# A decoder block on eight Trainium2 cores: the raw cross-attention query taken straight from the gated retention output

## The chip, the cores and the metric

One Trainium2 chip, all 8 cores; each core works on one of the 8 sequences of the batch (256 tokens of width 128) with the same program and no exchange between cores. The time is device microseconds of the slowest core for one launch. Lower is better.

## What is computed

The reference is a decoder layer with a norm behind each of three parts. The parts that the change touches are the first and the start of the second:

```python
def _layernorm(x): return (x - mean(x)) / sqrt(var(x) + 1e-5)

# retention, 4 heads, 32 wide for q and k, 64 for v
q, k = rotary(x @ Wq.T, x @ Wk.T); v = x @ Wv.T
scores = (q @ k.T) * decay_mask
o = scores @ v
rms = rsqrt(mean(o * o) + EPS)                      # per head
o_g = o * rms * g_norm_w * silu(x @ Wg.T)
x1 = _layernorm(x + o_g @ Wo.T)

# cross-attention, 16 heads of 8, 64 context rows
q = x1 @ w_q.T; k = ctx @ w_k.T; v = ctx @ w_v.T
x2 = _layernorm(x1 + (softmax(q @ k.T * 8 ** -0.5) @ v) @ w_o.T)

# mixture of experts: gate, best 2 of 8, silu(x @ w_e + b_e), mix, combine
out = _layernorm(x2 + ffn(x2))
```

## The kernel before

The 256 tokens are two tiles of 128, j = 0 and 1. Nothing loops over memory: all inputs are loaded once at the start into packs, from two DMA queues (SyncE's and ScalarE's), and five engines work through instruction lists written out by hand; each wait names one semaphore and a count. An engine takes its list in order, so an instruction that waits holds all behind it. TensorE's products all go through one helper (L756), its transposes through others (L780, L806, L952, L968, L983); an fp32 product is two instructions of TensorE, an fp32 transpose one.

Retention. TensorE projects q and k, VectorE applies the rotary factors, TensorE transposes (`rot_T`), forms the scores per head (`ret_scores`), VectorE multiplies by the decay (`decayed`), and `ret_out(j, n)` gives the heads' outputs in PSUM. Tile 1 also gets the contribution of tile 0 through a state matrix (`state_ps`, `state_bd`). ScalarE squares the output (`square`, L394), VectorE sums the squares (`sums_eps`, L582), GpSimd raises to the power -1/2 (`power`, L305), ScalarE takes Silu of the gate projection (`gate_out`, L398), VectorE multiplies (`gated` L587, `scaled` L592), giving `og`. TensorE transposes it (`g_T`, L806), ScalarE copies it to SBUF (`g_out`, L402, tile ogT).

The output weight is centred over its rows so that the projected sum has mean zero (VectorE's sum L577, GpSimd's mean and subtraction L329, L331) and scaled by the norm weight (VectorE L598), giving `w_ret`. The sum x + o_g Wo is made in two layouts: tokens on partitions (`ret_proj`, in sum1_ps) and features on partitions (`ret_proj_T`, in s1T_ps); `residual_1` adds the centred x to both. The second layout is copied to SBUF (s1T, VectorE L629 for tile 0, ScalarE L424 for tile 1) and then multiplied by the query weight (`query_proj`), copied again (`query`, L632 and L428), and `x_scores(j)` forms raw scores whose maxima per head VectorE takes (`head_max`, L625, two instructions a tile).

The rate of the first norm comes from sum1_ps: statistics, moments, variance (L520, L526, L531), GpSimd's power, a diagonal of the rate (L344). The query of tile 0 is scaled by the rate through a row of the rate spread by TensorE (`rate_row`, ScalarE L432, GpSimd L351); that of tile 1 by a product with the diagonal (`query_tok`, `scaled_query`, ScalarE L436). Then, for each tile, `x_scores_T(j)` forms scores with keys on partitions, `max_T(j)` transposes and scales the maxima, they are copied (maxT_sb, ScalarE L440, VectorE L647), `less_max(j)` subtracts them inside PSUM, ScalarE takes four exponentials (L445), and `av_strips(j, half)` multiplies by the values. `av_T`, `att_T`, `x_proj` lead to the second norm and the experts.

TensorE's order around the change: scores(0), rot_T(1), key, state, scores(1), ret_out(0), gate projection 0, state part and ret_out(1), gate projection 1, value, residual_1(0), g_T(0), residual_1(1), two keep-warm products, ret_proj_T(0), g_T(1), ret_proj(0), query_proj(0), ret_proj(1), ret_proj_T(1), x_scores(0), rate row, query_proj(1), query_tok, x_scores(1), scaled_query, x_scores_T(0), max_T(0), less_max(0), max_T(1), av_strips(0, 0), x_scores_T(1), less_max(1), av_strips(0, 1), av_T(0, 0), av_strips(1, 0), av_T(0, 1), residual_2(0), av_strips(1, 1). ScalarE's second table of functions, for the exponentials, is loaded at L452, after both g_out.

Of the kernel before, what the change touches and what calls it, by code (L numbers as in the profile page):

```python
# [40 lines left out]
centred centred_kept query query_kept stats1 moments1 var1_eps rate1 rate_diag rate_rows rate_rows_kept scaled_0 scaled_1 scaled_1_kept tokens_kept  # L41
# [8 lines left out]
LOADS = "x_loaded w_qk_loaded rope_loaded w_v_loaded w_g_loaded query_loaded out_w_loaded mid_loaded ffn_loaded bias_loaded bias_placed".split()  # L50

ONCE = """
warm_made ident_made centre_made consts_made causal_made decay_made eps_placed w_ret_sums w_ret_mean w_ret_centred v_zeros v_ones out_w_scaled ffn_w_hi ffn_w_lo ident_r_made pick_made max_zeros
# [11 lines left out]
    out_w=(("w_ret_o", 2 * D), ("norm_w", 1)),  # L65
    mid=(("w_xv", D), ("w_xo", D), ("iota_e", E)),
# [4 lines left out]
def post_ln_decoder(nc, a, out):  # L71
    ctx = ExitStack()
    with ctx:  # L73
# [24 lines left out]
        w_ret_o, norm_w, iota_e = pair("w_ret_o"), part["norm_w"], part["iota_e"]  # L98
# [4 lines left out]
        w_ret_mean = sb("w_ret_mean", [P, 2])  # L103
        w_ret_c = sb("w_ret_c", [P, 2, D])
        w_ret = sb("w_ret", [P, 2, D])
        pick = sb("pick", [P, GROUP, XK], F32R)
# [33 lines left out]
        s1T = sb("s1T", [D, T])  # L140
        query = sb("query", [D, T + P])
        query_s = sb("query_s", [D, T])
        rate_rows = sb("rate_rows_sb", [D, P])
# [73 lines left out]
        def s1T_ps(j):  # L217
            return bank[:, S1T[j], 256:256 + P]

        def rate_rows_ps():  # L220
            return bank[:, RATE_ROWS, 384:384 + P]

        def query_tok_ps():
            return bank[:, QUERY[1], 384:384 + D]

        def scaled_ps():
            return bank[:, SCALED, 256:256 + P]
# [57 lines left out]
        def _(pool):  # L285
# [52 lines left out]
            power(ssq_eps[:, 1, :], rms[:, 1, :], s["rms_eps"], s["rms_rate"], 2)  # L338
# [37 lines left out]
        def _(act):  # L376
# [3 lines left out]
            act.dma_start(part["out_w"][:, :], a["out_w"]).then_inc(s["out_w_loaded"], 16)  # L380
# [373 lines left out]
        def _(pe):  # L754
# [371 lines left out]
```

## Time and profile before

| | |
|---|---|
| median of 3 runs | 46.05 us (45.24 to 46.08) |
| the profiled execution | 44.73 us |
| its span, slowest core (7) | 42.9 us, the other cores 42.2 to 42.7 |
| granted TensorE clock | 1.000 on core 7, 0.993 or more on all |
| busy share of the span | TensorE 82%, weight load 61%, VectorE 53%, GpSimd 45%, ScalarE 43% |
| one VectorE product or sum of squares over 256 columns | 0.42 us |
| one of VectorE's maxima (128x512 to 128x8) | 0.69 us |
| "out_w", "mid" issued on ScalarE's queue | 2.20, 2.68; landed 7.3 and 7.9 us later |

The span runs from the first to the last instruction, the execution's own time is 1.8 us more. Busy shares average over stages with different limits, so the stage around the change is read from the chain of waits and the timeline.

### The profile page before, as it was taken

To read this page: it belongs to the slowest core of one execution; us is meant where nothing else is said; L and a number is where in the kernel's file an instruction comes from. 1 tells how busy PE (TensorE), PEld (TensorE's weight loads), DVE (VectorE), ACT (ScalarE), POOL (GpSimd) and SP (SyncE) were. 2 spreads that over 40 slices of the span, in tenths; PEclk is the share of its full clock that TensorE was granted. 3 is DMA by queue.
4 is the path that set the end of the run, shared out by engine and by line. 5 is a ranking of instruction groups with operands and counts; after the bars stand their busy time and mean duration, and the time that the engine had idled before them with its cause. 6 is when DMAs were issued, how large, how long until landed. Compare 5 with 4: busy or idle time off the path is not lost.

```text
span 42.9 us, 853 instructions; the slowest of 8 cores (42.2 to 42.9 us)
## 1 busy us (share of the span) xinstructions
PE 35.1 (82%) x284; PEld 26.4 (61%) x284; DVE 22.9 (53%) x88; ACT 18.6 (43%) x50; POOL 19.1 (45%) x44
## 2 busy tenths in 40 slices
PE   0999995999999899977956989989589999995000
PEld 0773864468997799554744745646179889882000
DVE  0000079488766756784872227285658989910600
ACT  0009103740618419741228382539325899147000
POOL 4997733013499900889999300005500049003600
PEclk9999999999999999999999999999999999999999
DMA  0269689750000100000000000000000000000021
GB/s 0 8 225 359 115 84 211 278 222 35 0 0 0 19 0 4 0 0 0 0 0 8 0 0 0 15 0 0 0 0 0 0 0 0 0 0 0 0 77 53
DMA packets 2020, 1.84 MB, mean 43 GB/s; under 512 B 736, under 2 KB 1888, under 8 KB 2016
## 3 DMA queue, kind: packets, MB, share of 16 engines
q1 hardware_dynamic: 1296, 1.13, 9.3%
q10 hardware_dynamic: 720, 0.66, 6.6%
q8 instruction: 2, 0.03, 0.3%
q14 instruction: 2, 0.02, 0.1%
HBM read 1.65 MB, written 0.13 MB: 41 GB/s over the span
## 4 chain that ended last, share of the span: by engine, by line
PE 68%; DVE 7%; ACT 6%; issue 6%; POOL 4%; POOLq 1%; DVEq 0%
PE bank L756 62%; POOL ln_rate L305 4%; ACT probsT L445 3%; PE bank L780 2%; PE bank L952 2%; PE bank L806 1%; POOLq L73 1%; DVE rot L553 1%; DVE og L592 1%; DVE by_cos L544 1%; DVE x L536 1%; ACT squares L394 1%; ACT query L428 1%; ACT y_squares L511 1%; DVE y L748 1%
## 5 line engine op out<-in xcount | busy, mean ns | idle before, releaser
L305 POOL TENSOR_TENSOR ln_rate<-ln_var,minus_half 128x1 f32<-128x1 f32 x6 | 3.3, 553 | 10.8 <-DVE ln_var L531 8.0
L756 PE MATMUL bank<-warm 128*128 128x256 bf16 x20 | 4.2, 376 | 1.1 <-POOL warm L286 1.1
L544 DVE TENSOR_TENSOR by_cos<-bank,rope_pack 128x256 f32<-128x256 f32 x2 | 0.8, 421 | 5.7 <-PE bank L756 5.7
L756 PEld LDWEIGHTS bank<-warm 128*128 128x128 bf16 x20 | 2.5, 131 | 2.1 <-POOL warm L286 1.0
L756 PE MATMUL bank<-ffn_r,x_r 128*128 128x512 f32 (+1 forms) x18 | 3.7, 351 | 0.0
L371 POOL TENSOR_TENSOR diag<-ident,w_all 128x128 f32<-128x128 f32 x4 | 1.5, 411 | 4.2 <-DVE w_all L726 4.2
L625 DVE TENSOR_REDUCE neg_max<-bank 128x8 f32<-128x512 f32 x4 | 2.8, 692 | 1.1 <-PE bank L756 1.0
L756 PEld LDWEIGHTS bank<-ffn_r,x_r 128*128 128x128 f32 x18 | 2.9, 192 | 0.4
L445 ACT ACTIVATE probsT<-bank 128x256 f32<-128x256 f32 x8 | 2.4, 389 | 1.4 <-PE bank L756 1.4
L480 ACT ACTIVATE h_sb<-bank 128x512 f32<-128x512 f32 x4 | 2.4, 592 | 0.8 <-PE bank L756 0.8
L382 ACT ACT_TABLE_LOAD x1 | 1.3, 1283 | 3.2 <-issue 3.2
L357 POOL TENSOR_TENSOR ffn_r<-ffn_pack,ffn_r 128x1032 fp32r<-128x1032 f32 x1 | 2.4, 2365 | 0.1
L756 PE MATMUL bank<-diag,h_sb 128*128 128x128 f32 x16 | 2.2, 280 | 0.0
L305 POOL TENSOR_TENSOR rms<-ssq_eps,minus_half 128x4 f32<-128x4 f32 x2 | 2.2, 1086 | 0.0
L756 PEld LDWEIGHTS bank<-v,ret_probs 128*128 128x128 f32 x16 | 2.0, 191 | 0.2
L756 PE MATMUL bank<-probsT,v_bd 128*32 128x128 f32 x32 | 1.7, 284 | 0.5 <-ACT probsT L445 0.4
L756 PE MATMUL bank<-v,ret_probs 128*128 128x64 f32 x16 | 2.1, 274 | 0.0
L748 DVE TENSOR_SCALAR y<-bank,ln_rate 128x128 f32<-128x128 f32 x2 | 0.7, 351 | 2.4 <-POOL ln_rate L305 2.4
L738 DVE SCALAR_TENSOR_TENSOR acc<-h_sb,w_all,acc 128x128 f32<-128x128 f32 x6 | 2.0, 390 | 0.0
L756 PEld LDWEIGHTS bank<-diag,h_sb 128*128 128x128 f32 x16 | 1.9, 192 | 0.0
L756 PE MATMUL bank<-w_qk_pack,x_pack 128*128 128x256 f32 x4 | 1.8, 614 | 0.1
L651 DVE COPY avT_sb<-bank 128x128 f32<-128x128 f32 x3 | 0.9, 292 | 1.9 <-PE bank L756 1.9
(157 smaller groups left out, 88.9 us busy)
## 6 DMA issues: line engine op xcount, KB each, us to landing
ffn_pack<-ffn_dram SPq DMA_DIRECT2D x1, 580.0 KB, 7.7
query_pack<-query_dram SPq DMA_DIRECT2D x1, 196.0 KB, 6.2
mid_pack<-mid_dram ACTq DMA_DIRECT2D x1, 132.0 KB, 7.9
out_w_pack<-out_w_dram ACTq DMA_DIRECT2D x1, 128.5 KB, 7.3
w_qk_pack<-w_qk_dram ACTq DMA_DIRECT2D x1, 128.0 KB, 3.4
x_pack<-x_dram SPq DMA_DIRECT2D x1, 128.0 KB, 3.2
w_v_pack<-w_v_dram ACTq DMA_DIRECT2D x1, 128.0 KB, 3.4
w_g_pack<-w_g_dram ACTq DMA_DIRECT2D x1, 128.0 KB, 6.4
```

What stands on the lines that cost most here:

```text
L305: pool.tensor_tensor(rate, var_eps, minus_half[:, 0:var_eps.shape[-1]], ALU.pow).then_inc(done, 1)
L357: pool.tensor_tensor(ffn_r[:, 1, :], ffn_w, ffn_r[:, 0, :].bitcast(F32), ALU.subtract).then_inc(s["ffn_w_lo"], 1)
L371: pool.tensor_tensor(diag[:, j, e, :], ident, w_all[:, j, e:e + 1].broadcast_to([P, P]), ALU.mult).then_inc(s["w_diag"], 1)
L382: act.preload_act_table_set("silu_and_others")
L445: act.activation(probsT[:, 2 * g:2 * g + 2, tokens], scoresT_ps(j, g), ACT.Exp)\
L480: act.activation(h[:, j, 4 * m:4 * m + 4, :], bank[:, Z_BANK[j] + m, :].rearrange("p (e d) -> p e d", d=D), ACT.Silu)\
L544: dve.tensor_tensor(by_cos[:, j, :, :, :], qk_heads(j), cos[:, j, :].unsqueeze(1).unsqueeze(1).broadcast_to([P, 2 * RH, 2, HALF]), ALU.mul ...
L625: dve.tensor_reduce(neg_max[:, j, two, 0:GROUP], bank[:, S_BANK[j] + 2 * m:S_BANK[j] + 2 * m + 2, 0:GROUP * XK].rearrange("p g (n k) -> p ...
L651: dve.tensor_copy(avT[:, j, half, :], av_strips_ps(j, half)).then_inc(s["av_strips_kept"], 1)
L738: dve.scalar_tensor_tensor(acc[:, j, n, :], h[:, j, e, :], w, acc[:, j, n - 1, :], ALU.mult, ALU.add).then_inc(mixed[j], 1)
L748: dve.tensor_scalar(y[:, j, :], sum3_ps(j), ln[2]["rate"][:, j:j + 1], None, ALU.mult).then_inc(s["y_kept"], 1)
L756: return pe.matmul(o, l, r, start=start, stop=stop, **k)
```

## The change

A matrix `w_query` = w_o (kept transposed) times the centred query weight is multiplied on the chip: `w_xq_c` = centring times w_xq, and with it w_o, a new load of 128 KB, gives w_query. The raw query is x times w_xq_c plus the gated output times w_query; the layout s1T and its copies go. The norm weight is applied as a scale in the copy of ogT; the output weight is centred and scaled on ScalarE (two instructions in place of GpSimd's two and VectorE's one); everything carries a factor 128, which the epsilon takes up. Both tiles of the query are transposed and scaled by a product with the diagonal. The variance of tile 1 is taken by ScalarE from squares. The gate projections go behind ret_out(1); the table load for exponentials goes ahead of g_out(0); av_strips(0, 0) goes behind less_max(1). The diff's core:

```diff
@@ DMA queue of ScalarE
             act.dma_start(part["out_w"][:, :], a["out_w"]).then_inc(s["out_w_loaded"], 16)
+            act.dma_start(part["w_o"][:, :], a["w_o"]).then_inc(s["w_o_loaded"], 16)
             act.dma_start(part["mid"][:, :], a["mid"]).then_inc(s["mid_loaded"], 16)
@@ GpSimd
-            pool.wait_ge(s["w_ret_sums"], 1)
-            pool.tensor_scalar(w_ret_mean[:, :], w_ret_sum[:, :], 1.0 / D, None, ALU.mult).then_inc(s["w_ret_mean"], 1)
-            pool.wait_ge(s["w_ret_mean"], 1)
-            pool.tensor_tensor(w_ret_c[:, :, :], w_ret_o, w_ret_mean[:, :].unsqueeze(2).broadcast_to([P, 2, D]), ALU.subtract).then_inc(s["w_ret_centred"], 1)
...
             power(ssq_eps[:, 0, :], rms[:, 0, :], s["rms_eps"], s["rms_rate"], 1)
+            power(ssq_eps[:, 1, :], rms[:, 1, :], s["rms_eps"], s["rms_rate"], 2)
             pool.wait_ge(s["bias_loaded"], 16)
...
             norm_rate(1, 0)
             diagonal_rate(0)
+            pool.wait_ge(s["squared_1"], 1)
+            pool.tensor_scalar(ln[0]["var"][:, 1:2], variance_1[:, :], EPS, None, ALU.add).then_inc(s["var1_eps"], 1)
             norm_rate(1, 1)
-            pool.wait_ge(s["rate_rows_kept"], 1)
-            pool.wait_ge(s["query_kept"], 1)
-            pool.tensor_tensor(query_s[:, 0:P], query[:, 0:P], rate_rows[:, :], ALU.mult).then_inc(s["scaled_0"], 1)
             diagonal_rate(1)
@@ ScalarE
-                act.activation(ogT[:, j, :, :], ogT_ps(j), ACT.Copy).then_inc(s["gT_kept"], 1)
+                act.activation(ogT[:, j, :, :], ogT_ps(j), ACT.Copy, scale=norm_w[:, 0:1]).then_inc(s["gT_kept"], 1)
...
+            act.wait_ge(s["w_xq_centred"], 1)
+            act.activation(w_xq_c[:, :], w_xq_ps, ACT.Copy).then_inc(s["w_xq_kept"], 1)
             square(0)
+            act.wait_ge(s["w_ret_sums"], 1)
+            for n in range(2):
+                act.activation(w_ret[:, n, :], w_ret_o[:, n, :], ACT.Identity, bias=w_ret_sum[:, n:n + 1], scale=float(D)).then_inc(s["w_ret_centred"], 1)
+            square(1)
             gate_out(0)
-            square(1)
+            gate_out(1)
...
+            def tokens_0_out():
+                act.wait_ge(s["stats1"], 1)
+                act.activation(s1[:, 0, :], sum1_ps(0), ACT.Copy).then_inc(s["tokens_0_kept"], 1)
+            def square_1():
+                act.wait_ge(s["ret_proj"], 2)
+                act.activation(squares_1[:, :], sum1_ps(1), ACT.Square, scale=D ** -0.5, accum_out=variance_1[:, :]).then_inc(s["squared_1"], 1)
...
-            gate_out(1)
+            act.preload_act_table_set("exp_and_others")
+            g_out(0)
             value_out()
-            g_out(0)
             g_out(1)
-            act.preload_act_table_set("exp_and_others")
-            centred_out(1)
-            rate_rows_out()
+            tokens_0_out()
+            query_t_out(0)
+            square_1()
             query_1_out()
-            scaled_out()
+            scaled_out(0)
+            query_t_out(1)
             max_out()
+            scaled_out(1)
@@ VectorE
             sums_eps(0)
+            sums_eps(1)
             gated(0)
-            dve.wait_ge(s["w_ret_centred"], 1)
-            dve.tensor_scalar(w_ret[:, :, :], w_ret_c[:, :, :], norm_w[:, 0:1], RV ** 0.5, ALU.mult, ALU.mult).then_inc(s["out_w_scaled"], 1)
-            sums_eps(1)
             scaled(0)
+            dve.wait_ge(s["w_query"], 1)
+            dve.wait_ge(s["value_proj"], 1)
+            dve.tensor_scalar(w_query[:, :, :], w_query_ps, float(D), None, ALU.mult).then_inc(s["w_query_kept"], 1)
+            gated(1)
+            scaled(1)
...
-            dve.wait_ge(s["centred"], 1)
-            dve.tensor_copy(s1T[:, 0:P], s1T_ps(0)).then_inc(s["centred_kept"], 1)
-            stats1(0)
             dve.wait_ge(s["query"], 1)
             dve.tensor_copy(query[:, 0:P], query_ps(0)).then_inc(s["query_kept"], 1)
+            stats1(0)
             moments(1, 0)
             variance(1, 0)
-            stats1(1)
-            moments(1, 1)
-            variance(1, 1)
-            dve.tensor_copy(s1[:, 0, :], sum1_ps(0)).then_inc(s["tokens_kept"], 1)
             head_max(0, 0)
             head_max(0, 1)
             head_max(1, 0)
             head_max(1, 1)
+            dve.tensor_copy(s1[:, 1, :], sum1_ps(1)).then_inc(s["tokens_1_kept"], 1)
+            dve.wait_ge(s["maxT"], 2)
+            dve.tensor_copy(maxT[:, P:T], max_ps(1)).then_inc(s["maxT_1_kept"], 1)
@@ TensorE
+            pe.wait_ge(s["centre_made"], 1)
+            mm(w_xq_ps, centre[:, :], w_xq).then_inc(s["w_xq_centred"], 1)
             mm(key_ps, w_xk, ctxT[:, 0:XK]).then_inc(s["key_proj"], 1)
...
-            pe.wait_ge(s["w_g_loaded"], 16)
-            pe.wait_ge(s["key_kept"], 1)
-            g_proj(0)
             pe.wait_ge(s["state_kept"], 1)
...
             last.then_inc(s["ret_out"], 1)
+            pe.wait_ge(s["w_g_loaded"], 16)
+            pe.wait_ge(s["key_kept"], 1)
+            pe.wait_ge(s["w_xq_kept"], 1)
+            g_proj(0)
             pe.wait_ge(s["decayed"], 2 * RH)
             g_proj(1)
+            pe.wait_ge(s["w_o_loaded"], 16)
+            for n in range(2):
+                last = mm(w_query_ps[:, n, :], w_o[:, n * P:(n + 1) * P], w_xq_c[:, :])
+            last.then_inc(s["w_query"], 1)
             pe.wait_ge(s["mid_loaded"], 16)
             mm(value_ps, ctxT[:, :], w_xv).then_inc(s["value_proj"], 1)
+            sum_x(0)
             pe.wait_ge(s["gate_kept"], 1)
-            pe.wait_ge(s["centre_made"], 1)
-            residual_1(0)
-            pe.wait_ge(s["out_w_scaled"], 1)
+            query_x(0)
             g_T(0)
-            pe.wait_ge(s["value_kept"], 2)
-            residual_1(1)
+            sum_x(1)
+            query_x(1)
+            pe.wait_ge(s["w_query_kept"], 1)
+            query_proj(0)
             pe.wait_ge(s["gate_kept"], 2)
-            keep_warm(0, 2)
-            ret_proj_T(0)
             g_T(1)
+            pe.wait_ge(s["w_ret_centred"], 2)
             ret_proj(0)
...
-            query_proj(0)
+            pe.wait_ge(s["key_masked"], 1)
+            pe.wait_ge(s["value_kept"], 2)
+            x_scores(0)
+            pe.wait_ge(s["gT_kept"], 2)
+            query_T(0)
             ret_proj(1)
-            ret_proj_T(1)
-            pe.wait_ge(s["key_masked"], 1)
-            x_scores(0)
-            rate_row()
             query_proj(1)
-            query_tok()
-            pe.wait_ge(s["stats1"], 2)
-            pe.wait_ge(s["tokens_kept"], 1)
+            pe.wait_ge(s["max"], 1)
+            scaled_query(0)
+            query_T(1)
+            pe.wait_ge(s["tokens_0_kept"], 1)
+            pe.wait_ge(s["squared_1"], 1)
             x_scores(1)
-            scaled_query()
+            pe.wait_ge(s["query_tok_kept"], 2)
             x_scores_T(0)
             max_T(0)
+            pe.wait_ge(s["max"], 3)
+            scaled_query(1)
             pe.wait_ge(s["pick_made"], 1)
             less_max(0)
             max_T(1)
...
-            av_strips(0, 0)
             pe.wait_ge(s["maxT_1_kept"], 1)
-            pe.wait_ge(s["tokens_kept"], 2)
+            pe.wait_ge(s["tokens_1_kept"], 1)
             x_scores_T(1)
             less_max(1)
+            av_strips(0, 0)
             av_strips(0, 1)
```

In the new code `query_proj(j)` is two products of w_query with ogT on top of `query_x(j)`, in the same PSUM tile; `query_T(j)` transposes the copied raw query, `query_t_out(j)` copies that, `scaled_query(j)` multiplies it by the diagonal and `scaled_out(j)` copies the result to query_s.

## Rows read from the trace of the kernel before

**Rows 1.** The page, the chain that ended last: share of the span by engine.
```profile
PE 68%; DVE 7%; ACT 6%; issue 6%; POOL 4%; POOLq 1%; DVEq 0%
```
**Rows 2.** The chain in order of time: start us, us, what (from 15 us on).
```profile
15.69 0.22 PE bank L806 x2
15.91 3.15 PE bank L756 x28
...
19.08 0.39 ACT query L428
...
21.86 0.29 ACT maxT_sb L440
...
23.52 1.28 PE bank L756 x32
24.81 0.66 ACT probsT L445 x2
...
28.25 0.30 DVE ln_stats L520
...
29.04 0.57 POOL ln_rate L305
```
**Rows 3.** Timeline, TensorE, 8.8 to 9.5: start, us, engine, instructions, [idle before <-releaser].
```profile
8.85 0.65 PE L756 MATMUL bank<-v,k_tok 128*128 128x256 f32 x2
...
9.44 0.31 PEld L756 LDWEIGHTS bank<-rotT_sb 32*128 32x128 f32 x8 [0.34 <-DVE ret_probs L563]
```
**Rows 4.** Timeline, 10.8 to 12.6: gate projections, state part, ret_out(1), first gate.
```profile
10.82 0.65 PE L756 MATMUL bank<-w_g_pack,x_pack 128*128 128x256 f32 x2
...
11.31 0.59 PE L756 MATMUL bank<-state_bd,rotT_sb 128*128 128x256 f32 x2
...
11.51 0.38 ACT L398 ACTIVATE gate<-bank 128x256 f32<-128x256 f32 x1
...
11.74 1.00 PE L756 MATMUL bank<-v,ret_probs 128*128 128x64 f32 x8
...
12.57 0.65 PE L756 MATMUL bank<-w_g_pack,x_pack 128*128 128x256 f32 x2
```
**Rows 5.** Timeline, 14 to 18: g_T(0), its copy, ret_proj_T(0), table load, next copy.
```profile
14.09 0.41 PE L806 MATMUL bank<-ident,og 128*128 128x128 f32 x2 [0.20 <-DVE og L592]
...
14.54 0.38 ACT L402 ACTIVATE ogT<-bank 128x256 f32<-128x256 f32 x1 [0.54 <-PE bank L806]
...
15.00 0.68 PE L756 MATMUL bank<-ogT,w_ret 128*128 128x128 f32 x4
...
16.35 1.28 ACT L452 ACT_TABLE_LOAD   x1
...
17.64 0.28 ACT L424 ACTIVATE s1T<-bank 128x128 f32<-128x128 f32 x1
```
**Rows 6.** Timeline, 15.7 to 18.3: a projection, x_scores(0), the first diagonal.
```profile
15.74 0.61 PE L756 MATMUL bank<-w_ret,ogT 128*128 128x128 f32 x4
...
17.47 0.71 PE L756 MATMUL bank<-key_bd,query 32*128 32x256 f32 x8
...
17.90 0.40 POOL L344 TENSOR_TENSOR rate_diag<-ident,ln_rate 128x128 f32<-128x128 f32 x1
```
**Rows 7.** Timeline, 20.6 to 23.5: x_scores_T(0), less_max(0), copy of the second maxima.
```profile
20.67 0.73 PE L756 MATMUL bank<-query_s,key_bd 32*128 32x128 f32 x16
...
22.28 0.44 PE L756 MATMUL bank<-maxT_sb,pick 32*128 32x128 f32 x8 [0.46 <-ACT maxT_sb L440]
...
23.18 0.29 DVE L647 CAST maxT_sb<-bank 128x128 fp32r<-128x128 f32 x1 [0.91 <-PE bank L756]
```
**Rows 8.** Timeline, 23.8 to 26.8: x_scores_T(1), av_strips(1, 0), av_strips(1, 1).
```profile
23.88 0.73 PE L756 MATMUL bank<-query_s,key_bd 32*128 32x128 f32 x16
...
25.50 0.43 PE L756 MATMUL bank<-probsT,v_bd 128*32 128x128 f32 x8
...
26.34 0.43 PE L756 MATMUL bank<-probsT,v_bd 128*32 128x128 f32 x8
```

More of the change, by code:

```diff
@@ L40 @@
 ret_scores decayed ret_out squared rms_eps rms_rate gated scaled gT gT_kept ret_proj
-centred centred_kept query query_kept stats1 moments1 var1_eps rate1 rate_diag rate_rows rate_rows_kept scaled_0 scaled_1 scaled_1_kept tokens_kept
+query query_kept query_1_kept squared_1 stats1 moments1 var1_eps rate1 rate_diag query_tok query_tok_kept scaled_q scaled_q_kept tokens_0_kept tokens_1_kept
 x_scores max maxT maxT_0_kept maxT_1_kept x_scoresT exp av_strips av_strips_kept av_strips_kept_act av inv att attT attT_kept x_proj
@@ L65 @@
     out_w=(("w_ret_o", 2 * D), ("norm_w", 1)),
+    w_o=(("w_o", VD),),
     mid=(("w_xv", D), ("w_xo", D), ("iota_e", E)),
@@ L97, in post_ln_decoder @@
         w_xk, w_xv, w_xo, w_xq = part["w_xk"], part["w_xv"], part["w_xo"], part["w_xq"]
-        w_ret_o, norm_w, iota_e = pair("w_ret_o"), part["norm_w"], part["iota_e"]
+        w_ret_o, norm_w, w_o, iota_e = pair("w_ret_o"), part["norm_w"], part["w_o"], part["iota_e"]
         ffn_w, comb_w = part["ffn_w"], part["comb_w"]
@@ L139, in post_ln_decoder @@
         s1 = sb("s1", [P, J, D])
-        s1T = sb("s1T", [D, T])
-        query = sb("query", [D, T + P])
+        query = sb("query", [D, T])
+        query_t = sb("query_t", [P, J, D])
         query_s = sb("query_s", [D, T])
-        rate_rows = sb("rate_rows_sb", [D, P])
+        squares_1 = sb("squares_1", [P, D])
+        variance_1 = sb("variance_1", [P, 1])
         rate_diag = sb("rate_diag", [P, J, P])
@@ L215, in sum1_ps, with query_t_ps, scaled_ps @@
             return bank[:, SUM1[j], 256:256 + D]
[L217 to L227, printed above, removed]
+        def query_t_ps(j):
+            return bank[:, QUERY_T[j], 256:256 + D]
+        def scaled_ps(j):
+            return bank[:, SCALED[j], 256:256 + P]
         def query_ps(j):
@@ L416, in value_out @@
                 act.wait_ge(s["v_zeros"], 1)
+                act.wait_ge(s["w_query_kept"], 1)
                 for w in range(2):
@@ L605, in _ @@
                 dve.memset(v_bd[XK * w:XK * w + XK, :, VW * w + XD:VW * w + XD + 1], 1.0).then_inc(s["v_ones"], 1)
-            gated(1)
-            scaled(1)
             def stats1(j):
@@ L797, in ret_out, with sum_x, query_x @@
                 return mm(o_ps(j)[:, vn], probs[:, n, j, :], v[:, j, vn], start=alone, stop=True, skip_group_check=True)
-            def residual_1(j):
-                mm(s1T_ps(j), centre[:, :], xT[j], stop=False, skip_group_check=True)
+            def sum_x(j):
                 mm(sum1_ps(j), xT[j], centre[:, :], stop=False, skip_group_check=True)
+            def query_x(j):
+                mm(query_ps(j), w_xq_c[:, :], xT[j], stop=False, skip_group_check=True)
             def g_T(j):
@@ L807, in g_T, with query_proj @@
                 last.then_inc(s["gT"], 1)
-            def ret_proj_T(j):
+            def query_proj(j):
                 pe.wait_ge(s["gT_kept"], j + 1)
                 for n in range(2):
-                    last = mm(s1T_ps(j), w_ret[:, n, :], ogT[:, j, n, :], start=False, stop=n == 1, skip_group_check=True)
-                last.then_inc(s["centred"], 1)
+                    last = mm(query_ps(j), w_query[:, n, :], ogT[:, j, n, :], start=False, stop=n == 1, skip_group_check=True)
+                last.then_inc(s["query"], 1)
             def ret_proj(j):
```

71 lines of the change are left out of this document (30 added, 41 removed).

## The prediction

> **What bounds the kernel now.** I read the page's chain shares first, then the chain of waits in order of time, then the timeline from 8 to 27 us. The shares [rows 1] put two thirds of the span on TensorE's instructions, but the pieces [rows 2] show two kinds of stretch. Up to 19.06 TensorE works without a gap worth naming (15.91 to 19.06 in one piece). From there the chain hops: ScalarE's copy of the second query tile (19.08), its copy of the maxima (21.86), the exponentials of the second tile (24.81), with TensorE pieces between. So in 16 to 26 us latency counts, not TensorE's sum of work, and what the change is worth is read at one place: when av_strips(1, 1) starts, 26.34 [rows 8]. Behind it everything is one latency chain that the diff does not touch, so its shift is the shift of the end. VectorE, GpSimd and DMA are not limits here.
>
> **Front, 8.5 to 15 us.** *The centred query weight* is one more fp32 product of 128 columns ahead of the key product. Such a product is two instructions of 128 columns, and a pair of them takes 0.22 on TensorE (15.69 in [rows 2]). The state product starts at 8.85 and needs 0.43 of issue, to 9.28; the next scores started only at 9.44, because VectorE released them [rows 3]. So of 0.22 only 0.06 is paid: they start at 9.50. Were that cover gone, it would be 0.22.
>
> *The gate projections move behind ret_out(1).* By the spacing in [rows 4] a gate projection is 0.49 (10.82 to 11.31), the state part 0.43, ret_out(1) 0.83. New: ret_out(0) from 9.94 to 10.88, state part to 11.31, ret_out(1) to 12.14, gates to 12.63 and 13.12. ScalarE's square follows the end of ret_out's issue by about 0.2 of drain, a gate follows its projection's start by 0.69 (10.82 and 11.51): square(1) 12.35 to 12.73, gate(0) 12.83 to 13.21, gate(1) 13.32 to 13.70. The two new scaled copies of the output weight on ScalarE (at most 0.38 each, the length of a copy of 256 columns in [rows 5]) fall between 11.46 and 12.35 and cost nothing; VectorE's sum for them is out by 11.3. On VectorE (0.42 for each of these, by the table ahead) sums_eps(1) ends at 13.19, gated(0) at 13.71, scaled(0) at 14.18. TensorE meanwhile does g_proj(1), two products for the fused matrix (0.44, to 13.56), value (0.22), sum_x and query_x (to 14.22), so g_T(0) starts 0.15 behind scaled(0), at 14.33, and its copy could start 0.45 later, at 14.78 (before: 14.09 and 14.54 [rows 5]).
>
> *The table load moves ahead of g_out(0).* Before, it lay at 16.35 and the copy behind it began at 17.64, which is 1.29 [rows 5]. Now it runs from 13.71 to 15.00, and g_out(0) waits for it: 15.00 instead of 14.78, a new wait worth 0.22. Queued behind it are value_out and g_out(1); only g_out(0) is awaited soon. In all g_out(0) is 0.46 late. Here a rule of the Trainium skill speaks against the change: "ScalarE: Activation LUTs", section "What ACT_TABLE_LOAD costs", gives a switch of sets 1283 ns for the load and about 1380 ns for a drain, about 2.66 us; by it g_out(0) would start at 16.37. The trace agrees with the first figure and shows none of the second.
>
> *GpSimd and VectorE.* The mean and the centring of the output weight leave GpSimd, the scaling leaves VectorE; VectorE's copy of the fused matrix takes some 0.42 (14.20 to 14.62), ahead of gated(1) and scaled(1), ready about 15.5. g_T(1) comes at 15.98, so it is covered by 0.5; without that cover its whole 0.42 would be paid. The new 128 KB load sits before "mid" on ScalarE's queue; by the table's landing times "mid" came about 10.6 and the fused matrix and value need the two at 13.1 and later, a cover of over 2 us. The removed two keep-warm products are 0.2 of filler.
>
> **Middle, 15 to 22 us.** This is where the change earns. It removes a whole hop: copy of the centred sum, then the query product. From g_out(0)'s end at 15.38 the gap to TensorE is 0.08 (14.92 to 15.00 in [rows 5]). query_proj(0) starts at 15.46 with four instructions, 0.52 until the next can start (their 0.68 in [rows 5] less 0.16 of drain), g_T(1) 15.98, ret_proj(0) 16.20 to 16.72. The query is copied 16.19 to 16.48 (0.68 and a hand-over of 0.05 behind the start, 0.29 long like the copy in [rows 7]), so x_scores(0) starts at 16.72 (before 17.47 [rows 6]): 0.75 early. Then transpose, ret_proj(1) and query_proj(1): to 18.52.
> Not so early is the rate. stats1(0) waits for ret_proj(0), 0.61 long [rows 6]: 16.85. From there by the later norm in [rows 2] 0.79 to the pow (28.25 to 29.04) and 0.57 in it, then by [rows 6] 0.40 for the diagonal, 0.05 behind: rate_diag(0) out at 18.66, scaled_query(0) at 18.80. Its copy (a product's 0.22, 0.30 of drain and hand-over, then 0.28) ends at 19.60. ScalarE has copied the second query (18.0 + 0.73 = 18.73 to 19.01), so the second transpose goes at 19.15 and is copied from 19.60 to 19.88, behind the scaled query; x_scores(1) holds TensorE from 19.26 to 19.91 (its 0.71 in [rows 6] less some drain). Hence x_scores_T(0) starts at about 19.98, before at 20.67 [rows 7]: 0.69 early. ScalarE has seven jobs in a row here (tokens, two transposes, square, query, two scaled); they are about 2 us of work between 17.2 and 19.9, so it is nearly the bound, and one more late job of 0.28 there is paid in full. VectorE's maxima of tile 1 start some 0.8 behind x_scores(1) and take 0.7 twice (the table ahead), so end at 21.5, in time for max_T(1) near 22.
> From x_scores_T(0) the old steps hold: less_max(0) 1.61 later, 21.59; the copy of the second maxima 0.90 later, 22.49 to 22.78 [rows 7].
>
> **End, 22 to 26 us.** av_strips(0, 0) goes behind less_max(1). Before, TensorE took it at 23.52 and began x_scores_T(1) only at 23.88 [rows 2, 8], though the maxima were out at 23.47. Now it can start 0.14 after the copy: 22.92, and the exponentials of tile 1, 0.91 behind, at 23.83: 0.96 early. The strips still have to be done: less_max(1) starts 23.38, takes 0.37, strips(0, 0) 0.36 (23.52 to 23.88), strips(0, 1) 0.36, then a transpose that waits for VectorE's copy until 24.67, strips(1, 0) at 24.78. From there 0.84 as before (25.50 to 26.34 [rows 8]): av_strips(1, 1) at 25.62. Of 0.96, TensorE's own work gives back 0.24. The shift is 26.34 - 25.62 = 0.72 us.
>
> **Sum.** The profiled execution took 44.73 us for a span of 42.9, so 44.0 afterwards; the median of the runs is 1.3 above it, and 0.72 off 46.05 is 45.33. I say 45.3. The bounds: the front costs between nothing (0.46 recovered by shorter waits) and 0.5 more than I took; the hand-overs to TensorE lie between 0.08 and 0.14 (ogT's 14.92 to 15.00 in [rows 5]; the maxima's 22.14 to 22.28 in [rows 2, 7]), eight of them in the chain.
>
> **Rivals.**
> 1. *Short hand-overs and a free ScalarE.* If the eight hops come at the lower gap and the transposed second query is not held behind the scaled one (0.3), x_scores_T(0) starts near 19.4 and the gain is 1.1 to 1.3: about 44.9. For it: TensorE has little left to do then. Against: the rate chain through GpSimd's pow is rigid.
> 2. *The middle gives nothing, only the order at the end.* The late gates (0.46) plus ScalarE's seven jobs eat the removed hop; then only the moved strips and the removed wait are left, 0.1 to 0.3 less what TensorE gives back: 45.9. For it: ScalarE's queue mixes jobs of both tiles in fixed order. Against: 0.69 of room as worked out.
> 3. *Slower: the table load in front of g_out(0).* Everything behind it hangs on this one copy one to one. It decides from 15.00 + 0.72 = 15.72. If the switch costs twice the 1.29 of its row when the engine has just finished the gates, g_out(0) starts at 16.29 and the kernel is 0.57 slower, 46.6. Against: the row shows the next copy 0.01 behind the load [rows 5]. The Trainium skill's page "ScalarE: Activation LUTs" would by its 2.66 us make it 0.65 slower, 46.7.
> That TensorE's clock falls I leave at a few per cent of chance: it waited 0.46 us ahead of less_max(0) [rows 7] in a run whose granted clock was 1.000 throughout, and the new waits are of that size.
>
> **Chances.** Forecast (gain 0.4 to 1.0) 0.52, rival 1 0.24, rival 2 0.13, rival 3 or another lateness in the front 0.11. The forecast's own range is 45.0 to 45.7. Two per cent of 46.05, about what a measurement of this kernel can tell from no change, is 0.92 us: all of rival 1 and a sixth of the forecast lie beyond it, 0.33; slower by over 2% needs 1.64 of lateness beyond my sum, more than rival 3 gives by itself, so rival 3 together with the clock or a second wait, 0.07; the rest 0.60. For eight in ten I reach from rival 1's far side, 44.5, to rival 3, 46.6, less its tail: 44.5 to 46.5.
>
> **What would show it.** Right: table load at 13.7 and g_out(0) directly behind it at 15.0; x_scores(0) near 16.7; rate_diag(0) out near 18.7; x_scores_T(0) near 20.0; exponentials of tile 1 about 23.8; av_strips(1, 1) near 25.6, and from there the old spacing to the end. Wrong in the front: gap between table load and copy, or gate(0) after 13.2. Wrong in the middle: ScalarE idle while TensorE waits for the rate, or the reverse. Wrong at the end: strips(0, 0) done long before strips(1, 0).

## The result

The changed kernel takes 0.989 of the time before (95% interval 0.986 to 0.992), 0.5 us less; 0.72 us less, 0.984, was forecast. The medians of 25 runs each are 44.44 and 45.91 us; they lie further apart than the ratio because more executions of the kernel before were disturbed (of 29 on record core by core, 14 had a core with a mean granted clock of 0.961 or less, against 1 of 27 of the changed kernel; why is open), and the ratios leave these out. The profiled execution took 44.39 us for a span of 42.3 (core 6, the slowest), before 44.73 and 42.9.

The page's shares of the chain that ended last, to be held against [rows 1]:

```profile
PE 68%; POOL 7%; ACT 6%; issue 6%; DVE 6%; POOLq 1%
```

TensorE's share is the same. The chain in order of time (start us, us, what) shows what stands where [rows 2] had its hops:

```profile
8.78 4.65 PE bank L756 x36
...
13.45 0.39 ACT gate L392
...
13.85 1.18 ACT L453
...
15.15 0.48 ACT ogT L396
...
17.94 0.56 POOL ln_rate L304
...
18.57 0.41 POOL rate_diag L338
...
23.01 1.30 PE bank L756 x31
...
39.82 0.35 DVE y L748
```

The piece "ACT L453" is the table load. It is on the chain now, with gate(1) ahead of it and g_out(0) behind it; so is the rate through GpSimd. ScalarE's copy of the second query (19.08 before) has left it. The copy of the centred sum, the hop that the change removes, was not on the chain before: from 15.91 to 19.06 TensorE worked there without a gap [rows 2].

The timeline of core 6, the rows that answer to [rows 3 to 8]:

```profile
8.57 0.76 DVE L570 TENSOR_TENSOR ret_probs<-bank,decay 128x256 f32<-128x256 f32 x2 [0.59 <-PE bank L756]
...
9.05 0.65 PE L756 MATMUL bank<-v,k_tok 128*128 128x256 f32 x2
...
9.63 0.31 PEld L756 LDWEIGHTS bank<-rotT_sb 32*128 32x128 f32 x8 [0.33 <-DVE ret_probs L570]
...
12.33 1.08 PE L756 MATMUL bank<-w_g_pack,x_pack 128*128 128x256 f32 x4
...
14.51 0.44 PE L808 MATMUL bank<-ident,og 128*128 128x128 f32 x2
...
15.15 0.48 ACT L396 ACTIVATE ogT<-bank,out_w_pack 128x256 f32<-128x256 f32 x1
...
17.05 0.71 PE L756 MATMUL bank<-key_bd,query 32*128 32x256 f32 x8
```
```profile
19.61 0.28 ACT L441 ACTIVATE query_s<-bank 128x128 f32<-128x128 f32 x1 [0.38 <-PE bank L756]
...
19.61 0.71 PE L756 MATMUL bank<-key_bd,query 32*128 32x256 f32 x8
...
19.79 0.27 ACT L433 ACTIVATE query_t<-bank 128x128 f32<-128x128 f32 x1
...
20.15 0.69 PE L756 MATMUL bank<-query_s,key_bd 32*128 32x128 f32 x16
...
21.72 0.44 PE L756 MATMUL bank<-maxT_sb,pick 32*128 32x128 f32 x8
...
23.89 1.21 ACT L450 ACTIVATE probsT<-bank 128x256 f32<-128x256 f32 x4 [0.53 <-PE bank L756]
...
24.68 0.33 PE L957 MATMUL bank<-ident,avT_sb 128*128 128x128 f32 x1 [0.20 <-DVE avT_sb L651]
...
24.93 0.43 PE L756 MATMUL bank<-probsT,v_bd 128*32 128x128 f32 x8
...
25.77 0.43 PE L756 MATMUL bank<-probsT,v_bd 128*32 128x128 f32 x8
```

The exponentials of tile 1 and the last output scaling had these rows before (the first in the timeline, the second in the chain):

```profile
24.79 1.21 ACT L445 ACTIVATE probsT<-bank 128x256 f32<-128x256 f32 x4 [0.86 <-PE bank L756]
...
40.38 0.35 DVE y L748
```

The reader is to see five shifts against the rows before: the scores of tile 1 0.19 late (9.63 for 9.44), g_out(0) 0.61 late (15.15 for 14.54), x_scores(0) 0.42 early (17.05 for 17.47), the exponentials of tile 1 0.9 early (23.89 for 24.79), av_strips(1, 1) 0.57 early (25.77 for 26.34). The last output scaling starts 0.56 early (39.82 for 40.38): as forecast, nothing behind av_strips(1, 1) moved by itself.

**A common zero.** The start of ret_scores(1) differs from core to core: 8.7 to 9.5 us before, 9.2 to 9.6 after. But from there the schedule is so rigid that on all eight cores of a run each later start is the same within 0.02 us (0.1 in e9; cores 2 and 7 of e10, whose clock fell, aside). So the experiments are read in starts counted from the start of ret_scores(1), median of the eight cores, in us. They tell apart a tenth of a us, where the timed ratios are good to some 0.3 us.

| | g_T(0) | g_out(0) | x_scores(0) | x_scores_T(0) | exp. of tile 1 | av_strips(1, 1) | last scaling |
|---|---|---|---|---|---|---|---|
| before | 4.65 | 5.10 | 8.03 | 11.23 | 15.35 | 16.90 | 30.94 |
| changed | 4.89 | 5.52 | 7.42 | 10.52 | 14.26 | 16.14 | 30.18 |
| e1 strips back | 4.89 | 5.52 | 7.42 | 10.51 | 14.59 | 16.15 | 30.19 |
| e2 load back | 4.89 | 5.36 | 7.26 | 10.42 | 14.11 | 15.99 | 30.04 |
| e3 gates back | 4.73 | 5.52 | 7.41 | 10.52 | 14.26 | 16.14 | 30.18 |
| e4 no centring product | 4.89 | 5.52 | 7.42 | 10.52 | 14.26 | 16.14 | 30.19 |
| e5 = e2 and e3 | 4.74 | 5.16 | 7.05 | 10.22 | 13.90 | 15.78 | 29.83 |
| e6 = e5, transpose early | 4.56 | 5.04 | 6.94 | 10.10 | 13.79 | 15.66 | 29.71 |
| e7 = e6, scores ahead | 4.56 | 5.04 | 6.93 | 10.10 | 13.66 | 15.60 | 29.64 |
| e8 rate out | 4.89 | 5.52 | 7.42 | 10.44 | 14.13 | 16.01 | 30.05 |
| e9 = e7, scaled(0) first | 4.29 | 4.71 | 7.00 | 10.10 | 13.72 | 15.65 | 29.70 |
| e10 before, strips moved | 4.65 | 5.10 | 8.03 | 11.24 | 15.02 | 16.90 | 30.93 |

From ret_scores(1) on, the change gains 0.76; ahead of it, it loses 0.22 (e4). The net of 0.54 agrees with the 0.57 of the slowest cores and the 0.5 of the timed runs.

### The profile page after: what moved, and what is told of

The parts are those of the page before. It is cut to its first block, busy times and chain, and to the rows that moved or that the text cites. A ratio compares the mean times of both kernels' runs of the same rounds, so it can differ in the third digit from the quotient of the medians.

```text
span 42.3 us, 857 instructions; the slowest of 8 cores (41.7 to 42.3 us)
## 1 busy us (share of the span) xinstructions
PE 35.5 (84%) x284; PEld 26.7 (63%) x284; DVE 21.9 (52%) x82; ACT 20.3 (48%) x57; POOL 18.1 (43%) x42
## 4 chain that ended last, share of the span: by engine, by line
PE 68%; POOL 7%; ACT 6%; issue 6%; DVE 6%; POOLq 1%
PE bank L756 62%; POOL ln_rate L304 5%; ACT L453 3%; PE bank L957 2%; PE bank L780 2%; DVE ln_stats L527 1%; POOLq L74 1%; ACT ogT L396 1%; DVE x L543 1%; POOL rate_diag L338 1%; ACT gate L392 1%; ACT y_squares L518 1%; DVE ln_mv L533 1%; DVE y L748 1%; DVE ln_var L538 1%
## 5 line engine op out<-in xcount | busy, mean ns | idle before, releaser
L570 DVE TENSOR_TENSOR ret_probs<-bank,decay 128x256 f32<-128x256 f32 x4 | 1.5, 420 | 0.7 <-PE bank L756 0.6
L380 ACT ACTIVATE v<-bank 128x256 f32<-128x256 f32 x2 | 0.8, 385 | 2.2 <-PE bank L756 2.2
```

What stands on the lines that cost most here:

```text
L570: dve.tensor_tensor(probs[:, n:n + heads, j, :], bank[:, SCORE_BANK + n:SCORE_BANK + n + heads, 0:P], decay[:, n:n + heads, :], ALU.mult). ...
```

## The experiments

My theory after the result: the removed hop earns about 1.0 us (g_out(0) to x_scores(0) took 2.93, now 1.90), and the front gives back 0.2 for the centring product and 0.4 for the late g_out(0). Open was which of the moved parts makes g_out(0) late, and whether the moved strips and the rate count. The rivals were the parts' prices as I had forecast them. The gain itself, the removed hop against the new order of TensorE's products, was not taken apart by a run; the section on why the prediction was right says what the traces show of it.

### e1: the moved strips, undone

```diff
+            av_strips(0, 0)
             pe.wait_ge(s["maxT_1_kept"], 1)
             pe.wait_ge(s["tokens_1_kept"], 1)
             x_scores_T(1)
             less_max(1)
-            av_strips(0, 0)
             av_strips(0, 1)
```

> The changed kernel with av_strips(0, 0) back in its old place ahead of x_scores_T(1). Theory (TensorE's work after less_max(1) gives everything back): the exponentials of tile 1 start about 0.3 us later than in the changed kernel, near 24.2, but av_strips(1, 0) then starts with no wait behind them, near 24.9, and av_strips(1, 1) near 25.8, unchanged; the time is within 0.1 us of the changed kernel. Rival (the moved strips are a part of the gain): av_strips(1, 1) 0.2 to 0.3 later and the time 0.2 to 0.3 us longer.

Time 0.990 of before (0.982 to 0.997), the changed kernel 0.989. Core 0's timeline:

```profile
23.94 1.21 ACT L450 ACTIVATE probsT<-bank 128x256 f32<-128x256 f32 x4 [0.87 <-PE bank L756]
...
24.65 0.16 PEld L756 LDWEIGHTS bank<-probsT,v_bd 128*32 128x32 f32 x8 [0.31 <-ACT probsT L450]
...
25.49 0.43 PE L756 MATMUL bank<-probsT,v_bd 128*32 128x128 f32 x8
```

The exponentials of tile 1 come 0.33 later, and TensorE now waits 0.31 for them ahead of av_strips(1, 0), a wait that the changed kernel doesn't have (its row at 24.93 names none). There the moved strips stand in its place, and behind them a wait of 0.20 for VectorE's copy ahead of the transpose at 24.68. av_strips(1, 1) is where it was (16.15 for 16.14). The move turns one wait into work and another wait: worth nothing.

### e10: the same part alone, on the kernel before

```diff
-            av_strips(0, 0)
             pe.wait_ge(s["maxT_1_kept"], 1)
             pe.wait_ge(s["tokens_kept"], 2)
             x_scores_T(1)
             less_max(1)
+            av_strips(0, 0)
             av_strips(0, 1)
```

> The kernel before with one part of the change alone: av_strips(0, 0) behind less_max(1). Theory (the part gives nothing by itself): the exponentials of tile 1 start 0.25 to 0.35 earlier than 15.35 behind ret_scores(1), av_strips(1, 1) stays within 0.05 of 16.90. Rival (as in my prediction, the part is worth up to 0.3 less what TensorE gives back): av_strips(1, 1) 0.1 to 0.2 earlier.

Only the trace is used, not the time of this one execution (47.09 us), in which the clock of cores 2 and 7 fell. On the other cores the exponentials are 0.33 earlier and av_strips(1, 1) is unchanged at 16.90. Seen from both sides, the part has no price.

Core 2 by windows (busy time of PE, PEld, DVE, ACT, POOL, then the granted clock):

```profile
22.00:23.00 1.00, 0.57 (x9) 0.53 (x10) 0.42 (x3) 0.41 (x2) 1.00 (x1) 1.00 0.03 8
23.00:24.00 1.00, 0.57 (x6) 0.41 (x9) 0.29 (x1) 1.00 (x4) 0.92 (x3) 0.85 0.00 0
24.00:25.00 1.00, 1.00 (x24) 1.00 (x23) 0.00 (x0) 0.08 (x1) 0.07 (x1) 0.50 0.00 0
```

TensorE was busy for 0.57 of each of the two us from 22 to 24, and its clock fell to the lower level, 1.2 GHz, in the second. Why it did so in this execution, and not in the profiled one of the kernel before, is open.

### e2: the table load back behind g_out(1)

```diff
-            act.preload_act_table_set("exp_and_others")
             g_out(0)
             value_out()
             g_out(1)
+            act.preload_act_table_set("exp_and_others")
```

> The changed kernel with the table load for the exponentials back behind g_out(1). Theory (the load's cost of 0.2 us ahead of g_out(0) is cheaper than any later place, as ScalarE has no room between 17 and 20): g_out(0) starts near 14.95 in place of 15.15, but the load runs from about 17.0 to 18.3, the copy of the second query ends near 19.6 in place of 19.2, and x_scores_T(0) starts 0.3 to 0.4 later; the time is 0.3 to 0.4 us longer. Rival (only the wait for g_out(0) counts): 0.2 us shorter.

My theory falls. Time 0.985 of before (0.977 to 0.993), not to be told from the changed kernel's 0.989 by itself, but in the trace g_out(0) starts 0.16 and av_strips(1, 1) 0.15 earlier. ScalarE catches up after the load, as core 6 shows:

```profile
16.97 1.28 ACT L456 ACT_TABLE_LOAD   x1
...
18.27 0.28 ACT L425 ACTIVATE s<-bank 128x128 f32<-128x128 f32 x1
...
18.44 0.27 ACT L433 ACTIVATE query_t<-bank 128x128 f32<-128x128 f32 x1
...
18.60 0.28 ACT L429 ACTIVATE squares<-bank 128x128 f32<-128x128 f32 x1
18.76 0.21 ACT L429 ACTIVATION_READ_ACCUMULATOR squares<-bank 128x1 f32 x1
18.85 0.29 ACT L437 ACTIVATE query<-bank 128x128 f32<-128x128 f32 x1
```

Copies whose records are 0.28 long start 0.17 apart, so tokens, transpose, square and second query are through in 0.87 us. I had priced them at 0.28 and more each, and took ScalarE for nearly full. The trace agrees with the Trainium skill ("ScalarE: Activation LUTs", "What ACT_TABLE_LOAD costs") that back-to-back instructions of ScalarE overlap by about 93 ns: here 0.28 less 0.17 is 0.11.

### e3: the gates' place, undone

```diff
+            pe.wait_ge(s["w_g_loaded"], 16)
+            pe.wait_ge(s["key_kept"], 1)
+            pe.wait_ge(s["w_xq_kept"], 1)
+            g_proj(0)
             pe.wait_ge(s["state_kept"], 1)
...
-            pe.wait_ge(s["w_g_loaded"], 16)
-            pe.wait_ge(s["key_kept"], 1)
-            pe.wait_ge(s["w_xq_kept"], 1)
-            g_proj(0)
             pe.wait_ge(s["decayed"], 2 * RH)
@@ ScalarE
-            square(1)
             gate_out(0)
+            square(1)
             gate_out(1)
@@ VectorE
-            sums_eps(1)
             gated(0)
+            sums_eps(1)
             scaled(0)
```

> The changed kernel with gate projection 0 back ahead of the state part on TensorE, and gate_out(0) and gated(0) back ahead of the second square and sum. Theory (the load, and so gate(1), sets g_out(0), not gate(0)): g_T(0) starts 0.3 to 0.5 earlier than 14.51, the load starts unchanged near 13.85 and g_out(0) near 15.15; the time is within 0.1 us of the changed kernel. Rival (the moved gates are what makes the front late): g_out(0) and the end 0.24 to 0.4 earlier.

Time 0.987 of before (0.979 to 0.996). g_T(0) starts 0.16 earlier, less than I expected, for it queues behind the fused matrix, value and query_x(0) on TensorE. g_out(0) and the end do not move. Core 0:

```profile
13.01 0.38 ACT L392 ACTIVATE gate<-bank 128x256 f32<-128x256 f32 x1
...
13.41 1.28 ACT L453 ACT_TABLE_LOAD   x1
...
13.92 0.38 PE L808 MATMUL bank<-ident,og 128*128 128x128 f32 x2
...
14.70 0.47 ACT L396 ACTIVATE ogT<-bank,out_w_pack 128x256 f32<-128x256 f32 x1
```

The transpose is out by 14.30, and the copy starts at 14.70, directly behind the load's end at 14.69; the load itself starts directly behind gate(1), which ends at 13.39. So gate(1), and not gate(0), sets g_out(0), by way of the load.

### e5: both

The edits of e2 and e3 together.

> The changed kernel with both the gates' order and the table load as before the change (the two edits of e2_load_back and e3_gates_back together). Theory (with the load out of the way g_out(0) follows g_T(0) directly, so the gates' place now counts): g_T(0) starts 0.14 us earlier than in the changed kernel, as in e3_gates_back, g_out(0) 0.3 earlier, and av_strips(1, 1), counted from ret_scores(1), starts 15.85 behind it in place of 16.14. Rival (something behind g_out(0), the rate or ScalarE's jobs after the late load, bounds the middle): 15.99 as in e2_load_back.

Time 0.982 of before (0.978 to 0.987). av_strips(1, 1) at 15.78, 0.36 earlier than changed, where e2 gave 0.15 and e3 nothing. The gates' place is worth 0.21 as soon as the load no longer hides it. Of the 0.42 by which the change makes g_out(0) late, these two moved parts are 0.36.

### e4: without the centring product

```diff
-            mm(w_xq_ps, centre[:, :], w_xq).then_inc(s["w_xq_centred"], 1)
@@ ScalarE
-            act.wait_ge(s["w_xq_centred"], 1)
-            act.activation(w_xq_c[:, :], w_xq_ps, ACT.Copy).then_inc(s["w_xq_kept"], 1)
+            act.activation(w_xq_c[:, :], w_xq, ACT.Copy).then_inc(s["w_xq_kept"], 1)
```

> The changed kernel without the product that centres the query weight (ScalarE copies the loaded weight instead): the centring of the query weight is left out. Theory (the 0.16 us between the state product and the scores of tile 1 is a step of TensorE itself and covers nothing): ret_scores(1) starts 0.2 earlier than 9.63, the table load and g_out(0) 0.2 earlier, the time is 0.2 us shorter. Rival, as in my prediction (VectorE's decay releases those scores, so the product is covered but for 0.06): 0.06 us earlier at each of these places and no change of the time that can be seen.

Core 0:

```profile
7.94 0.44 PE L779 MATMUL bank<-ident,rot 128*128 128x128 f32 x2
8.21 0.33 PE L755 MATMUL bank<-query_pack 128*128 128x64 f32 x2
8.38 0.65 PE L755 MATMUL bank<-v,k_tok 128*128 128x256 f32 x2
8.98 0.50 PE L755 MATMUL bank<-rotT_sb 32*128 32x128 f32 x8
```

From rot_T(1) to ret_scores(1) it is 1.04 here as before the change (8.40 to 9.44), and 1.24 to 1.29 with the product: the product costs all of its 0.21 to 0.22. The state product starts 0.60 ahead of ret_scores(1) here and 0.58 in the changed kernel (9.05 to 9.63), where VectorE's decay, which the row's releaser names, was out at 9.33 already. Core 7 of e1, where the load `query_pack` came late and the state product with it, shows it best:

```profile
8.06 0.76 DVE L570 TENSOR_TENSOR ret_probs<-bank,decay 128x256 f32<-128x256 f32 x2 [0.49 <-PE bank L756]
...
8.88 0.65 PE L756 MATMUL bank<-v,k_tok 128*128 128x256 f32 x2
...
9.46 0.31 PEld L756 LDWEIGHTS bank<-rotT_sb 32*128 32x128 f32 x8 [0.33 <-issue]
```

The decay was out at 8.82, 0.64 ahead of the scores; the distance from the state product is again 0.58, and this time the profile names no releaser. In the kernel before, the decay was out at 9.39 and 0.58 behind the state product is 9.43: the two waits were level, so its row alone could not tell them apart.

The step is a change from full-array products to row groups of 32. The Trainium skill ("TensorEngine Tiling (Array Packing)", "Key Properties") says that a change of tiling mode drains TensorE; the trace agrees with 0.43 of issue and 0.16 more. No run here has this step without the change of mode, so that it is the cause is not shown.

Behind ret_scores(1) all is as in the changed kernel. Ahead of it the cores of one execution lie up to 1.0 us apart (ret_scores(1) starts at 8.72 to 9.68 in e4), so the 0.2 shows in distances and not in absolute starts. Timed: 0.987 of before (0.979 to 0.995), which alone would not tell 0.2 us from nothing.

### e8: the rate out of tile 0's query

```diff
-                pe.wait_ge(s["rate_diag"], j + 1)
-                mm(scaled_ps(j), query_t[:, j, :], rate_diag[:, j, :]).then_inc(s["scaled_q"], 1)
+                if j:
+                    pe.wait_ge(s["rate_diag"], 2)
+                mm(scaled_ps(j), query_t[:, j, :], rate_diag[:, j, :] if j else ident).then_inc(s["scaled_q"], 1)
```

> The changed kernel with scaled_query(0) multiplying by the identity instead of the rate's diagonal, so the first norm's rate is left out of tile 0's query and nothing of tile 0's query waits for GpSimd. Theory (the rate chain and the in-order work on TensorE and ScalarE are nearly level): scaled_query(0) starts 0.3 earlier, but x_scores(1), which waits behind the second query's copy, moves 0.1 at most, and x_scores_T(0) and av_strips(1, 1) with it 0.1. Rival (as in my prediction, the rate sets the middle by itself): x_scores_T(0) 0.3 earlier.

Read from the trace of one execution. x_scores_T(0) starts 0.08 earlier and av_strips(1, 1) 0.13. scaled_query(0) itself goes 0.37 earlier (9.12 for 9.49), directly behind query_proj(1). The rate stands on the chain of waits, but behind it ScalarE's second query and TensorE's order are nearly level.

### e6 and e7: down to the next bound

e6 is e5 with g_T(0) ahead of two other products:

```diff
+            g_T(0)
             sum_x(0)
             pe.wait_ge(s["gate_kept"], 1)
             query_x(0)
-            g_T(0)
```

> e5_gates_load_back, with g_T(0) ahead of sum_x(0) and query_x(0) on TensorE. Theory (g_out(0) sets the end one to one down to here): g_T(0) starts when scaled(0) is out, about 0.4 earlier than in e5_gates_load_back, the query product of tile 0 follows 0.3 to 0.4 earlier, and av_strips(1, 1) starts 15.5 us behind ret_scores(1); the time is 0.5 to 0.6 us below the changed kernel. Rival (the load behind g_out(1) is then the bound, as ScalarE's copies cannot start before it ends): no gain over e5_gates_load_back.

Time 0.981 of before (0.976 to 0.985). g_T(0) gained 0.18, not 0.4: scaled(0) was itself late, behind the second sum of squares on VectorE. g_out(0) gained 0.12, as it starts 0.48 behind the transpose's start here and 0.42 in e5, and x_scores(0), the exponentials and the end gained the same 0.11 or 0.12. So g_out(0) still sets the end one to one; query_proj(0) now follows directly behind sum_x(1) and query_x(1).

e7 adds, in x_scores_T(1), the row groups 0 to 2 ahead of the wait for the maxima, group 3 behind it:

```diff
-                for n in range(2):
-                    for g in range(GROUPS):
+                for n, g in [(n, g) for part in (((0, 1, 2), (3,)) if j else ((0, 1, 2, 3),)) for n in range(2) for g in part]:
+                        if j and (n, g) == (0, 3):
+                            pe.wait_ge(s["maxT_1_kept"], 1)
...
-            pe.wait_ge(s["maxT_1_kept"], 1)
             pe.wait_ge(s["tokens_1_kept"], 1)
             x_scores_T(1)
```

> e6_transpose_early, with three of the four row groups of x_scores_T(1) issued ahead of the wait for the copied maxima of tile 1, and only the fourth behind it. Theory (the stretch from the maxima's copy to less_max(1) is a latency of the chain): less_max(1) and av_strips(1, 1) start 0.2 us earlier than in e6_transpose_early. Rival (TensorE's strips bound the end, as e1_strips_back showed for the moved strips): less_max(1) earlier, av_strips(1, 1) unchanged.

Time 0.978 of before (0.974 to 0.983), so 1.7 to 2.6% faster than before, and its interval does not meet the changed kernel's (0.986 to 0.992), though the two were not timed side by side. In the trace its last scaling starts 0.54 ahead of the changed kernel's. The exponentials gain 0.13, av_strips(1, 1) 0.06: between theory and rival, as the strips give half back. Of the versions run, this is the one to keep.

### e9: the first root first

```diff
             gated(0)
-            sums_eps(1)
             scaled(0)
+            sums_eps(1)
```

> e7_scores_ahead, with scaled(0) ahead of sums_eps(1) on VectorE, so that it starts when the first root is out and does not queue behind the second sum of squares. Theory (g_T(0) and g_out(0) still set the end): g_T(0), counted from ret_scores(1), starts near 4.3 in place of 4.56, g_out(0) near 4.8 in place of 5.04, query product and x_scores(0) 0.25 to 0.35 earlier, av_strips(1, 1) near 15.35 in place of 15.60. Rival (the second tile takes over: its root comes 0.4 later and g_out(1) with it, and the table load behind it): g_out(1) unchanged or later and av_strips(1, 1) within 0.1 of 15.60.

Time 0.977 of before (0.970 to 0.984), not to be told from e7. g_out(0) gains 0.33, the end nothing (15.65). Core 7:

```profile
15.31 0.42 DVE L599 TENSOR_TENSOR og<-u,rms 128x256 f32<-128x256 f32 x1 [0.22 <-POOL rms L304]
...
15.88 0.41 PE L808 MATMUL bank<-ident,og 128*128 128x128 f32 x2
...
16.16 0.68 PE L756 MATMUL bank<-w_ret,ogT 128*128 128x128 f32 x4
```

The second root is out later, scaled(1) with it, and on TensorE g_T(1) stands ahead of ret_proj(0), so tile 0's rate waits for tile 1. The rival holds: with g_out(0) at 4.71 the second tile sets the time. Where between 4.71 and 5.04 that begins isn't shown, as the same edit made tile 1 late. Whether ret_proj(0) ahead of g_T(1) would free it wasn't tried.

## Why the prediction was right, and where it was not

- **Result.** 0.72 us was forecast, 0.54 came: the likeliest case, within its gain of 0.4 to 1.0. The absolute time missed: I said 45.3 us and 45.0 to 45.7, and the median is 44.44. I had added the 1.3 by which the median of three runs stood above the profiled execution before; after the change the two are 0.05 apart (44.44 and 44.39). 0.989 of the same 46.05 is 45.5.
- **Place.** Table load at 13.85 for 13.7, g_out(0) at its end, x_scores_T(0) at 20.15 for 20.0, exponentials at 23.89 for 23.8 and av_strips(1, 1) at 25.77 for 25.6 stand. Two were missed by twice as much: x_scores(0) at 17.05 for 16.7 and rate_diag(0) out at 18.97 for 18.66. From g_out(0) to x_scores(0) I forecast 1.72, and it is 1.90.
- **The removed hop.** It is not what the whole gain hangs on, as I had argued; here the order of TensorE's products counts as well. Between g_out(0) and x_scores(0), 2.93 became 1.90. Of these 1.03, 0.73 are in the time to the query's copy (2.07 to 1.34), where the hop went. The other 0.30 lie between that copy and x_scores(0), which before stood behind ret_proj(1) and ret_proj_T(1). At x_scores_T(0), where the gain is read, x_scores(1) is only 0.19 earlier (10.17 to 9.98 behind ret_scores(1)). The other 0.52 of the 0.71 lie between x_scores(1) and x_scores_T(0), 1.06 before and 0.54 now. The kernel before shows what stood there:

```profile
18.33 1.41 DVE L625 TENSOR_REDUCE neg_max<-bank 128x8 f32<-128x512 f32 x2 [0.29 <-PE bank L756]
...
18.99 0.45 POOL L351 TENSOR_TENSOR query_s<-query,rate_rows_sb 128x128 f32<-128x128 f32 x1 [0.18 <-ACT rate_rows_sb L432]
...
19.61 0.71 PE L756 MATMUL bank<-key_bd,query 32*128 32x256 f32 x8 [0.56 <-ACT query L428]
...
20.26 0.49 PE L756 MATMUL bank<-rate_diag,query 128*128 128x128 f32 x2
```

The two things that x_scores_T(0) waits for, tile 0's scaled query and its maxima, were out at 19.44 and 19.74. It started at 20.67, because tile 1's scaled_query, at 20.26, stood ahead of it in TensorE's list; at the changed kernel's 0.54 behind x_scores(1) it would have been 20.15, an estimate. The change puts that product behind max_T(0), and ScalarE's copy of it behind that of the maxima, an order that needs no fused matrix. The kernel before with this order alone was not run, so how the 0.76 divides between the removed hop and the order stays open.

- **The centring product: a term that was mis-sized.** I let VectorE cover all of its 0.22 but 0.06. e4 shows that nothing covered it: the gap was TensorE's own, level with VectorE's decay before the change, and I took the releaser in the row for its only cause. That is 0.15 to 0.16 of the missing 0.18.
- **Two errors that cancelled.** On top of this lateness, the copy of g_out(0) was 0.10 longer than I took and its hand-over to TensorE 0.14 (15.63 to 15.77) where I took 0.08; hence x_scores(0) and the rate 0.3 late. From scaled_query(0) to x_scores_T(0) it was then 1.03 (19.12 to 20.15) where I took 1.18, chiefly because the second transpose's copy starts 0.18 behind the scaled query's (19.61 and 19.79), not a whole copy behind it. That x_scores_T(0) was only 0.17 late is in part luck.
- **The copy of g_out.** I took 0.38 for it; with a scale read from a column it is 0.48, and such a copy lies ahead of each query product. The Trainium skill ("ScalarE: Activation LUTs", "What ACT_TABLE_LOAD costs") gives about 93 ns for each such operand; the trace agrees with 0.10.
- **Gates 0.24 and load 0.22, added to 0.46.** The sum is near the measured 0.42, but as separate prices both are wrong: e3 shows the gates worth 0 while the load is there, e2 the load 0.15, e5 both 0.36. The load waits for gate(1), the transpose for gate(0); the later one counts.
- **ScalarE nearly full in the middle.** Wrong: e2 pushed its jobs behind the load and lost nothing. What held x_scores_T(0) was order: x_scores(1) at 19.61, then the second transpose's copy, behind the scaled query, as I had it.
- **The end.** I let TensorE give back 0.24 of 0.96; it is 0.33 of 0.90. The transpose went at 24.68, as I had it (24.67), but av_strips(1, 0) at 24.93 and not 24.78.
- **Rival 2** fell: the middle gave 0.71 at x_scores_T(0), and e1 and e10 refute that the moved strips count by themselves.
- **Rival 1** fell, as the hand-overs were not shorter (0.14 behind g_out(0), 0.11 from the second maxima's copy, 22.90, to x_scores_T(1), 23.01) and the second transpose was still held behind the scaled query. ScalarE was free, as it said. **Rival 3**'s mechanism, the load in front of g_out(0), is real, but at its single price: load 13.85 to 15.13, copy at 15.15. Of the drain behind the load that the Trainium skill's page states, no trace here shows anything, in either place of the load. **The new load** of 128 KB was covered, as forecast: behind ret_scores(1) no row of a compute engine names a load as its releaser.
- **The clock** did not matter in the runs compared. Core 2 after the change, the windows 8 to 38 and 38 to 42 us (busy time of PE, PEld, DVE, ACT, POOL, then the granted clock):

```profile
8.00:38.00 30.00, 28.03 (x259) 21.86 (x255) 18.88 (x74) 17.26 (x50) 12.14 (x21) 1.00 0.06 18
38.00:42.00 4.00, 0.47 (x3) 0.28 (x2) 0.70 (x2) 0.74 (x4) 1.06 (x2) 0.72 0.11 33
```

It was at its upper level, 2.4 GHz, until TensorE had all but ended (three matmuls are left), so the mean clock of 0.974 that this core shows costs nothing.

## What to carry to other kernels

Take a gap ahead of an instruction for cover only if it moves with the releaser's time; a gap that stays the same while the releaser moves is the engine's own. Where a change removes work and also reorders a list that is taken in order, hold the start of each product against the time when its operands were out: what lies between is the order's, and it may be had without the rest of the change. Two waits that end at the same instruction are not added but compared, and undoing one of them says nothing about the other until both are undone. In a kernel this rigid, count every start from one common event, and a single trace tells apart a tenth of a us that these timed runs cannot.

## What the runs showed of the hardware

- Copies of 128 columns on ScalarE, one right behind the other, start 0.17 us apart with records of 0.28; a scale from a column makes one of 256 columns 0.48 in place of 0.38.
- From the state product to the row groups of 32 of ret_scores(1), TensorE took 0.58 to 0.60 us from start to start, 0.16 more than the product's issue of 0.43, with or without the centring product ahead. The figure isn't the same everywhere: x_scores(0), also in row groups, started 0.54 behind ret_proj(0) (16.51 to 17.05), with 0.45 for its four instructions (15.34 to 15.79 on core 0 of e6).
- A table load of 1.28 us was followed by the next copy 0.01 to 0.02 us behind its end, both right after Silu and right after a copy.
